# A one-hot window of 80 columns per tile in place of 144 columns per pair of tiles, in a graph kernel's segment sum

## The diff under test

Each of the eight tiles gets its own window of 80 nodes (WIN = 80). The comparison writes 8 x 80 columns in place of 8 x 144, the matmuls have 80 columns and no longer accumulate over two tiles, and there are eight additions of 3 x 80 columns in place of four of 3 x 144. VectorE reads eight window starts in place of four ahead of the first addition. `radial` now stands after addition 1, `basis` after addition 3, and additions 4 to 7 follow. The two reductions over pairs in `windows` become one copy. WIN is also the limit of the branch for further windows.

```diff
--- before.py
+++ after.py
@@ -46,7 +46,6 @@
 LMAX, WMAX = max(LENS), max(WS)
 
 G = 8
-NPAIR = G // 2
 GIN = 16 * G
 LEAD = 6
 EVEN = 8
@@ -62,8 +61,8 @@
 SRC, DST, CNT, SH = 1, 2, 3, 4
 
 FC = 3
-WIN = 144
-AGGW = NBLK * P + WIN + 8
+WIN = 80
+AGGW = NBLK * P + 152
 FAR = -(-N // WIN)
 WORK = 15300
 
@@ -162,8 +161,8 @@
         rb, rbf = sb("rb", [P, G, RBF]), sb("rbf", [P, G * RBF])
         dst_c = sb("dst_c", [P, G])
         minmax, diag = sb("minmax", [G, 2]), sb("diag", [G, 2, G])
-        win0, winmax, span4 = sb("win0", [P, NPAIR]), sb("winmax", [P, NPAIR]), sb("span4", [P, NPAIR])
-        win0_i, span_i = sb("win0_i", [P, 2, NPAIR], I32), sb("span_i", [P, 2], I32)
+        limits, span_t = sb("limits", [P, 2, G]), sb("span_t", [P, G])
+        win0_i, span_i = sb("win0_i", [P, 2, G], I32), sb("span_i", [P, 2], I32)
         dloc = sb("dloc", [P, 2, G])
 
         cnt16 = sb("cnt16", [P, G, P], BF16)
@@ -821,7 +820,7 @@
             odd = dve.value_load(plan[0:1, 2:3], min_val=0, max_val=1)
 
             sh = [recw[:, s, :, SH:SH + 4] for s in range(2)]
-            PER = 24
+            PER = 23
             before = step[0]
 
             class Steps:
@@ -891,18 +890,14 @@
             def windows(g, s, own):
 
                 dve.wait_ge(s_bc, g + 1)
-                lows = ps_x[:, 2 * P:2 * P + G].rearrange("p (q t) -> p q t", t=2)
-                highs = ps_x[:, 2 * P + G:2 * P + 2 * G].rearrange("p (q t) -> p q t", t=2)
-                own.did(v.tensor_reduce(win0[:, :], lows, AX_X, ALU.min))
-                a = own.did(v.tensor_reduce(winmax[:, :], highs, AX_X, ALU.max))
+                ends = ps_x[:, 2 * P:2 * P + 2 * G].rearrange("p (k t) -> p k t", k=2)
+                a = own.did(v.tensor_copy(limits[:, :, :], ends))
                 own.need(a)
-                a = own.did(v.tensor_tensor(span4[:, :], winmax[:, :], win0[:, :], ALU.subtract))
-                v.tensor_copy(win0_i[:, s, :], win0[:, :]).then_inc(s_win, 1)
-                v.tensor_tensor(dloc[:, s, :].rearrange("p (q t) -> p q t", t=2),
-                                recw[:, s, :, DST].rearrange("p (q t) -> p q t", t=2),
-                                win0[:, :].unsqueeze(2).broadcast_to([P, NPAIR, 2]), ALU.subtract).then_inc(s_win, 1)
+                a = own.did(v.tensor_tensor(span_t[:, :], limits[:, 1, :], limits[:, 0, :], ALU.subtract))
+                v.tensor_copy(win0_i[:, s, :], limits[:, 0, :]).then_inc(s_win, 1)
+                v.tensor_tensor(dloc[:, s, :], recw[:, s, :, DST], limits[:, 0, :], ALU.subtract).then_inc(s_win, 1)
                 own.need(a)
-                v.tensor_reduce(span_i[:, s:s + 1], span4[:, :], AX_X, ALU.max).then_inc(s_win, 1)
+                v.tensor_reduce(span_i[:, s:s + 1], span_t[:, :], AX_X, ALU.max).then_inc(s_win, 1)
 
             def messages(g, s, i, own):
                 gs, gv = gath[:, s, :, 0:MUL], gath[:, s, :, MUL:C].rearrange("p t (m c) -> p t m c", m=3)
@@ -946,7 +941,7 @@
 
 
 
-                dve.wait_ge(s_add, NPAIR * g + NPAIR + 2)
+                dve.wait_ge(s_add, G * g + G + 2)
                 dve.sem_inc(s_far, 1)
                 with dve.Fori(1, FAR) as k:
                     with dve.If(span >= WIN * k):
@@ -959,13 +954,13 @@
                         one_hot(s).then_inc(s_wdve, 1)
                         dve.wait_ge(s_wdve, 3 * turn + 3)
                         v.tensor_copy(hot16[:, :, :], hot[:, s, :, :]).then_inc(s_whot, 1)
-                        for q in range(NPAIR):
+                        for q in range(G):
                             start = dve.value_load(win0_i[0:1, s, q:q + 1], min_val=0, max_val=NBLK * P)
-                            dve.wait_ge(s_wsum, NPAIR * turn + q + 1)
-                            dve.wait_ge(s_wadd, NPAIR * turn + q + 1)
+                            dve.wait_ge(s_wsum, G * turn + q + 1)
+                            dve.wait_ge(s_wadd, G * turn + q + 1)
                             add_window(q, start).then_inc(s_wadd, 1)
                         dve.reg_add(far_turns, far_turns, 1)
-                dve.wait_ge(s_wadd, NPAIR * dve.snap(far_turns) + 1)
+                dve.wait_ge(s_wadd, G * dve.snap(far_turns) + 1)
                 dve.sem_inc(s_far, 1)
 
             def one_hot_of(g, s):
@@ -974,9 +969,9 @@
                 one_hot(s).then_inc(s_hot, 1)
 
             def add_sum(g, s, q, start):
-                dve.wait_ge(s_sum, NPAIR * g + q + 1)
-
-                dve.wait_ge(s_add, NPAIR * g + q + 2)
+                dve.wait_ge(s_sum, G * g + q + 1)
+
+                dve.wait_ge(s_add, G * g + q + 2)
                 add_window(q, start).then_inc(s_add, 1)
 
             own = Steps(before)
@@ -1019,16 +1014,14 @@
                 if following:
                     windows(g + 1, 1 - s, own)
                     one_hot_of(g + 1, 1 - s)
-                start = [dve.value_load(win0_i[0:1, s, q:q + 1], min_val=0, max_val=N - 1) for q in range(NPAIR)]
-
-                add_sum(g, s, 0, start[0])
-                if ahead:
-                    radial(g + 2, s, i + 1, own)
-                add_sum(g, s, 1, start[1])
-                if ahead:
-                    basis(g + 2, s, own)
-                add_sum(g, s, 2, start[2])
-                add_sum(g, s, 3, start[3])
+                start = [dve.value_load(win0_i[0:1, s, q:q + 1], min_val=0, max_val=N - 1) for q in range(G)]
+
+                for q in range(G):
+                    add_sum(g, s, q, start[q])
+                    if ahead and q == 1:
+                        radial(g + 2, s, i + 1, own)
+                    if ahead and q == 3:
+                        basis(g + 2, s, own)
                 span = dve.value_load(span_i[0:1, s:s + 1], min_val=0, max_val=N)
                 with dve.If(span >= WIN):
                     far_windows(g, s, span)
@@ -1043,7 +1036,7 @@
             def last_half(i, s, own, following=True):
 
                 half(i, s, own, ahead=False, following=following)
-                dve.wait_ge(s_add, NPAIR * (2 * i + s) + NPAIR + 2)
+                dve.wait_ge(s_add, G * (2 * i + s) + G + 2)
                 dve.sem_inc(s_settled, 1)
 
             edge_loop(dve, "turns_dve", loops_n, turn, s_far)
@@ -1205,14 +1198,10 @@
                 pe.wait_ge(s_diag, g + 1)
                 mm(ps_x[:, 2 * P:2 * P + 2 * G], ones[0:G, :], diag[:, :, :], start=True, stop=True).then_inc(s_bc, 1)
 
-            def pair_sum(q, s):
+            def tile_sum(q, s):
                 for c in range(2):
-                    for t in range(2):
-                        mm(ps_s[q % 2][:, c, :], msg[:, 2 * q + t, P * c:P * (c + 1)], hot[:, s, 2 * q + t, :],
-                           start=(t == 0), stop=(t == 1))
-                for t in range(2):
-                    last = mm(ps_s[q % 2][:, 2, :], cnt16[:, 2 * q + t, :], hot16[:, 2 * q + t, :], start=(t == 0), stop=(t == 1))
-                return last
+                    mm(ps_s[q % 2][:, c, :], msg[:, q, P * c:P * (c + 1)], hot[:, s, q, :], start=True, stop=True)
+                return mm(ps_s[q % 2][:, 2, :], cnt16[:, q, :], hot16[:, q, :], start=True, stop=True)
 
             far_turns = pe.alloc_register("far_turns_pe")
             pe.reg_mov(far_turns, 0)
@@ -1222,11 +1211,11 @@
                     with pe.If(span >= WIN * k):
                         turn = pe.snap(far_turns)
                         pe.wait_ge(s_whot, turn + 2)
-                        for q in range(NPAIR):
+                        for q in range(G):
                             if q >= 2:
 
-                                pe.wait_ge(s_wadd, NPAIR * turn + q)
-                            pair_sum(q, s).then_inc(s_wsum, 1)
+                                pe.wait_ge(s_wadd, G * turn + q)
+                            tile_sum(q, s).then_inc(s_wsum, 1)
                         pe.reg_add(far_turns, far_turns, 1)
 
             radial_mlp(0, 0, True)
@@ -1245,10 +1234,10 @@
                 pe.wait_ge(s_msgc, 2 * g + 2)
                 pe.sem_inc(s_pe, 1)
                 span = pe.value_load(span_i[0:1, s:s + 1], min_val=0, max_val=N)
-                for q in range(NPAIR):
-
-                    pe.wait_ge(s_add, NPAIR * g + q + 1)
-                    pair_sum(q, s).then_inc(s_sum, 1)
+                for q in range(G):
+
+                    pe.wait_ge(s_add, G * g + q + 1)
+                    tile_sum(q, s).then_inc(s_sum, 1)
                 with pe.If(span >= WIN):
                     far_windows(span, s)
                 pe.sem_inc(s_pe, 1)
```

## The computation

```python
rbf = cut * rbf                       # cut is 0 where the distance d > 6
h = silu(rbf @ fc_w1 / sqrt(8)); h = silu(h @ fc_w2 / sqrt(64))
w00, w01, w10, w11 = split(h @ fc_w3 / sqrt(64), 4, axis=1)
gs, gv = l1_s[edge_src], l1_v[edge_src]
msg_s = concatenate([w00*gs*sh0, o11], axis=1)          # 64 values
msg_v = concatenate([o01, o10], axis=1)                 # 64 x 3 values
agg_s = segment_sum(msg_s, edge_dst) / cnt
agg_v = segment_sum(msg_v, edge_dst) / cnt
l2_s, l2_v = agg_s @ lin2_ws * a * inv2, einsum(agg_v, lin2_wv) * a * inv2
alpha = tanh(agg_s @ alpha_w * a * inv2)
out = x + concatenate([sc_s + alpha * l2_s, sc_v + alpha * l2_v])
```

## The kernel as it stood

| | |
|---|---|
| time, median of 3 | 697.17 us (690.76 to 698.22) |
| the profiled execution | 699.22 us, span 697.5 us |
| busy: TensorE matmul / weight load | 440.7 us (63%) / 345.5 us (50%) |
| busy: VectorE / ScalarE / GpSimd | 451.9 us (65%) / 193.9 us (28%) / 418.1 us (60%) |
| mean granted TensorE clock | 0.803 |
| chain that ended last | GpSimd 28%, TensorE 21%, issue 20%, VectorE 17%, ScalarE 7%, DMA 4% |

### One profiled run, no edit

How to read it: one execution, slowest core, us unless ns; L and a number is a source line. 1 busy time by engine, 2 the same in 40 slices (tenths; PEclk the granted TensorE clock), 3 DMA queues, 4 the chain that set the end, 5 groups by cost and what they waited for, 6 DMA issues and landing times.

```text
span 697.5 us, 9026 instructions
## 1 busy us (share of the span) xinstructions
PE 440.7 (63%) x2170; PEld 345.5 (50%) x2170; DVE 451.9 (65%) x1309; ACT 193.9 (28%) x479; POOL 418.1 (60%) x442
## 2 busy tenths in 40 slices
PE   1747994454077776887756747565668755567485
PEld 0436774332056654665535535444546534555485
DVE  6888788237377777777766565656666665565445
ACT  3412667212023333333330322333022232122200
POOL 3078773407045767677777777777777777774000
PEclk9999998655578879768996886969785889767798
DMA  9941332901001111111111111111111111111024
GB/s 218 312 81 18 70 68 55 293 24 34 6 25 38 28 44 28 38 29 25 21 36 35 35 28 25 24 32 37 38 31 27 23 31 37 37 32 35 3 58 131
DMA packets 45116, 38.20 MB, mean 55 GB/s; under 512 B 21563, under 2 KB 40984, under 8 KB 44684
## 3 DMA queue, kind: packets, MB, share of 16 engines
q1 hardware_dynamic: 31564, 17.16, 10.2%
q0 software_dynamic: 12800, 13.95, 10.0%
q10 hardware_dynamic: 694, 6.43, 2.8%
HBM read 23.74 MB, written 13.63 MB: 54 GB/s over the span
## 4 chain that ended last, share of the span: by engine, by line
POOL 28%; PE 21%; issue 20%; DVE 17%; ACT 7%; DMA 4%; DVEq 2%; ACTq 0%; POOLq 0%; SPq 0%
POOL rec_st L440 16%; POOL work L445 12%; PE ps L1211 6%; PE ps L1280 3%; DVE big L1010 2%; PE ps L1200 2%; PE ps L1194 2%; ACT work L608 2%; PE ps L1191 2%; DMA rec_st<-rec_tab,ids_g 2%; DVEq L1022 1%; PE ps L1148 1%; PE ps L1151 1%; DVE work L926 1%; DVE work L768 1%
## 5 line engine op out<-in xcount | busy, mean ns | idle before, releaser
L445 POOL DMA_INDIRECT work<-l_tab,src_g x200 | 197.4, 987 | 128.3 <-DVE src_g L847 70.4
L1211 PE MATMUL ps<-work 128*128 128x144 f32 x800 | 158.2, 356 | 111.8 <-DVE big L940 59.2
L1211 PEld LDWEIGHTS ps<-work 128*128 128x128 f32 x800 | 137.5, 242 | 120.3 <-DVE big L940 65.2
L440 POOL DMA_INDIRECT rec_st<-rec_tab,ids_g x152 | 153.9, 1013 | 46.4 <-issue 45.4
L940 DVE TENSOR_TENSOR big<-big,ps 128x432 f32 x100 | 60.3, 603 | 54.4 <-PE ps L1214 39.8
L452 POOL DMA_INDIRECT rec_st<-rec_tab,ids x48 | 60.3, 1255 | 44.9 <-DVE ids L792 30.5
L1200 PE MATMUL ps<-w,work 128*128 128x256 f32 x200 | 71.9, 522 | 17.2 <-ACT work L624 17.2
L1200 PEld LDWEIGHTS ps<-w,work 128*128 128x128 f32 x200 | 49.9, 262 | 54.8 <-ACT work L624 45.9
L616 ACT ACTIVATE sinv<-frac 128x64 f32<-128x64 f32 x25 | 6.4, 256 | 224.7 <-DVE frac L859 224.7
L608 ACT ACTIVATE work<-work,recw 128x128 f32<-128x128 f32 x200 | 60.8, 389 | 8.9 <-DVEq L1047 8.9
L1194 PE MATMUL ps<-work,w 128*128 128x512 f32 x50 | 37.8, 847 | 17.2 <-ACT work L622 17.2
(11 more groups left out here) (173 smaller groups left out, 758.0 us busy)
## 6 DMA issues: line engine op xcount, KB each, us to landing
rec_tab<-big ACTq DMA_DIRECT2D x1, 4200.0 KB
work<-l_tab,src_g POOLq DMA_INDIRECT x200
base<-in_x SPq DMA_DIRECT2D x4, 768.0 KB, 9.6
l_tab<-lsb SPq DMA_DIRECT2D x12, 256.0 KB, 2.3
out_x<-base SPq DMA_DIRECT2D x6, 448.0 KB
rec_st<-rec_tab,ids_g POOLq DMA_INDIRECT x152, 2.3
big<-in_edge_attr SPq DMA_DIRECT2D x1, 2100.0 KB
rec_tab<-big ACTq DMA_DIRECT2D x1, 1400.0 KB
```

The source lines that it names most:

```text
L440: po.indirect_dma_start(rec_st[:, s, REC * t:REC * t + REC], None, rec_tab, bass.IndirectOffsetOnAxis(ids_g[:, s, t:t + 1], 0)).then_inc(s ...
L445: po.indirect_dma_start(gath[:, s, t, :], None, l1_tab, bass.IndirectOffsetOnAxis(src_g[:, s, t:t + 1], 0)).then_inc(s_gat[s], 16)
L1211: mm(ps_s[q % 2][:, c, :], msg[:, 2 * q + t, P * c:P * (c + 1)], hot[:, s, 2 * q + t, :], start=(t == 0), stop=(t == 1))
```

## Timing with the edit

Change in run time: +17.1%.

With the change the kernel takes 812.76 us (810.39 to 816.43, 4 runs) against 694.37 us (690.76 to 698.22, 4 runs) before: a ratio of 1.171, 95% interval 1.162 to 1.180. (The page before has the median of its first three runs, 697.17 us.) The profiled execution took 811.66 us, its span is 809.9 us, and TensorE's mean granted clock is 0.641 (0.803 before).

A forecast was written before the change was run, and what follows sets the result against it. The chain through VectorE, TensorE and ScalarE, 17.05 us plus 4.6, was to bound the loop at about 21.5 us a group, above GpSimd's 20.0. To 697 us this added 47 us, plus 4 in the last groups: 748 us, range 718 to 775.

The forecast's parts named there:

- What sets the pace: Group loop: GpSimd's 16 gathers take 20.0 us a group; the chain through VectorE, TensorE and ScalarE needs 17.05 us.
- 3 us of slack: Group loop before the change: the room of the 17.05 us chain under GpSimd's 20.0 us a group.
- The loads: VectorE's queue before the first addition: eight window starts, not four, 0.6 us apart, delay that addition by 2.4 us.
- Additions and their order: Around the basis part: two more additions of some 0.4 us; tiles 6 and 7 waiting for additions 4 and 5, 1.5 to 1.8 us.
- the forecast's 21.5: Group loop: the chain's predicted period after the change, about 21.5 us, above GpSimd's 20.0.
- The step that failed: Chain's period per group: added costs of together 4.6 us bring it from 17.05 to about 21.5 us.
- The tail: End of the kernel: the last groups add about 4 us.
- its 47 us up to there: Up to group 23's sum: 22 periods from the first sum at 195 us give 668 us, against 621 before.
- the narrower matmul: TensorE's sums: the number of weight loads stays, so narrower matmuls gain at most 1 us a group.

## Review

### Why the prediction had the direction right and the size wrong

The forecast was 748 us, from 718 to 775; the kernel took 812.76 us. The main cause: the change makes the chain through VectorE, TensorE and ScalarE longer, from 17.0 to 23.9 us a group, past the 20.0 us that GpSimd's 16 gathers take. Three costs add up to that: 2.6 us for four more register loads in front of the first addition, 2.9 us for TensorE at its lower clock behind sums of 80 columns, and 1.4 us for eight additions in their new order. With four loads alone (the odd tiles' own window starts left out) the changed kernel took 745.65 us, 67 us less than 812.76. With sums of 144 columns alone, over the same 80-column one-hot and with the same eight loads, it took 768.66 us, 44 us less. With both it took 704.99 us, 108 us less and 1.6% above the kernel before. As ratios to the kernel before these are 1.171 for the change, 1.075, 1.106 and 1.016. Loads and clock are therefore nearly all of the loss that can be taken back; the additions' 1.4 us fit under GpSimd once the others are gone. Taken out alone they might have saved some 30 us, by an estimate from 1.4 us in 22 periods, and no run shows it.

Point by point:

- **What sets the pace.** The forecast read that GpSimd's own issue, 20.0 us a group, set the pace, with 3 us of slack under it. That held. When four spare loads were added to the kernel before, its first addition came 2 us later, and the kernel lost only 2.1% (709.8 us), since the chain's period of 18.7 us still fitted under 20.0.
- **The loads.** The forecast put four more loads at 0.6 us each, 2.4 us. The first addition moved from 2.78 to 5.24 us after the comparison where VectorE's queue was the limit before, so 2.46 us. Halving the loads took the period from 23.9 to 21.3 us. The Trainium skill, "DMA: Bandwidth & Descriptors", section "Latency and other measured facts", gives a `tensor_load` a floor of about 600 ns. The trace agrees with that as a pitch, 0.61 us from the start of one to the start of the next; the instruction itself shows 0.30 us.
- **Additions and their order.** The forecast said that tiles 6 and 7 would hold the MLP's transposes up behind the basis part, and that loads and order together would cost 4.6 us (its terms as given add up to between 4.3 and 5.0). With the clock brought back by wide sums, eight loads and eight additions give a period of 21.0 us in the groups in which VectorE does not pause at the turn of its loop, against the forecast's 21.5. So this part was sized well. With four loads and wide sums the period is about 18.4 us in groups that wait for nothing else, so additions and order are 1.4 us of it.
- **The step that failed.** The forecast made the new period as 17 us plus 4.6. That leaves the time behind the transposes as it was, with the MLP as fast as before, and it gave no reason: TensorE's clock is in none of its terms. From the transposes to the next comparison the chain took 8.9 us before (236.25 to 245.18) and 11.3 us after (419.01 to 430.34). Those 2.4 us in each group are the missing term, and the period was 23.9 us and not 21.5. Over 22 groups this makes 52 us, and 748 + 52 = 800 us. (The lower clock's other 0.5 us lie within the sums, where the forecast expected a small gain.)
- **The tail.** The forecast gave the last groups 4 us. From the 23rd comparison to the end, the span took 79.3 us before and 92.8 us after: 13.5 us more. It also read the start of group 23's sum in the kernel before as 621 us, where the trace has 618, so its 47 us up to there should have been 50. These two make nearly all of the rest, some 13 us.
- **The reason for the clock.** The forecast booked the narrower matmul as a saving of at most 1 us. The obvious suspect for the lower clock is the 4.3 us in which TensorE stands still between the second and the third tile's sum. It is not that. With most of that time filled with matmuls nobody needed, the clock was 1.00 through it and fell to 0.50 during the narrow sums that follow, and the kernel still took 804.36 us. With four loads TensorE never stood still for more than 2.2 us between the first comparison and the 23rd, and still the clock was 0.50 in the 4 us behind the transposes in all 23 groups. With four loads and sums of 144 columns it stood still for 2.5 us or more in most groups and for up to 4.8 us, and the clock there was 0.88 or more in all 23. With eight loads and 144 columns it was 1.00 in all 23. So the width of the sums' matmuls decided whether the MLP had its clock. How width does that inside the chip stays open.
- **A cost that stayed hidden.** With the MLP at full clock the kernel with eight loads took 768.66 us and not 748. In nine groups, where VectorE's loop turns, it starts its next work 3.5 us or more after its last addition, in place of 0.9, and the period there is 23.4 us in place of 21.0. That is some 22 us in all, which the forecast has no term for. In the changed kernel the slow MLP covers this pause. With four loads it is gone but for two turns; why it comes with the longer loop was not tested.

Windows of one group in the changed kernel: us, then busy us and count of TensorE's matmuls, its weight loads, VectorE, ScalarE and GpSimd, then the granted clock.

```profile
406.37:408.37 2.00, 1.22 (x10) 1.06 (x10) 0.82 (x1) 0.00 (x0) 1.39 (x3) 1.00 0.03 2
408.37:410.37 2.00, 0.00 (x0) 0.00 (x0) 0.00 (x0) 0.00 (x0) 1.70 (x2) 0.63 0.07 4
410.37:412.37 2.00, 0.31 (x2) 0.31 (x2) 0.63 (x2) 0.00 (x0) 0.14 (x1) 0.50 0.04 2
412.37:414.37 2.00, 1.89 (x10) 1.64 (x9) 1.93 (x13) 0.40 (x2) 0.69 (x1) 0.50 0.11 18
414.37:416.37 2.00, 1.85 (x9) 1.85 (x10) 1.68 (x8) 0.05 (x1) 1.39 (x3) 0.50 0.20 53
416.37:418.37 2.00, 1.70 (x10) 1.45 (x9) 0.99 (x3) 0.00 (x0) 1.70 (x2) 0.50 0.23 66
```

And the sums of one group in the kernel before, from 228.15 us on:

```profile
230.15:232.15 2.00, 2.00 (x11) 1.91 (x11) 0.88 (x5) 0.00 (x0) 1.39 (x3) 0.50 0.04 2
232.15:234.15 2.00, 2.00 (x11) 1.91 (x11) 1.89 (x11) 0.45 (x2) 1.62 (x2) 0.50 0.08 4
234.15:236.15 2.00, 2.00 (x16) 1.95 (x16) 1.84 (x7) 0.00 (x0) 1.46 (x2) 0.83 0.06 4
236.15:238.15 2.00, 1.63 (x14) 1.17 (x11) 1.10 (x4) 0.27 (x1) 1.39 (x3) 1.00 0.07 3
```

Before, in this group, the sums of 144 columns ran without a gap at the lower clock, and it came up just ahead of the MLP; behind the transposes it was 0.83 or more in 17 of 23 groups. After, the clock falls in the idle time (1.00, 0.63, 0.50), and it does not come back in the sums behind. The Trainium skill, "TensorE: Matmul & The Clock Gate", section "Part 1: The HAM clock gate", says that the throttled state is the default and that activity releases it. The kernel before agrees, where the clock rose behind dense sums. Busy time in the profile does not tell the cases apart, though: with four loads the narrow sums filled 3.47 of 3.50 us and the clock stayed at 0.50, while more columns in the same instructions brought it back and made the kernel 44 us faster.

### What to carry to other kernels

Splitting work into more, smaller pieces multiplies what each piece costs in front of it. Count the register loads on the queue of the engine that must act first: here each is 0.61 us, whatever the size of the window that it finds. Before you book a narrower matmul as a saving, look at what runs behind it and at the granted clock there, as a stretch of wide matmuls may be what brings the clock up for the part that sets the time. Where one engine hides another chain, add up all the costs against the slack: 2 us of loads alone cost 2.1% here, and all the costs together 17%. And when an experiment takes one cost away, see whether another that it had hidden comes to light, as the pause at the turn of the loop did.

### What the hardware showed that was not expected

- Matmuls of 144 columns in place of 80, with the same instructions and weight loads and the first addition at the same time, took the mean clock of the span from 0.641 to 0.741 and the time from 812.76 to 768.66 us, although the extra columns are of no use.
- A row of the profile can show TensorE busy without the clock rising: in the run with four loads, the narrow sums fill 3.47 of 3.50 us at a clock of 0.50, and the MLP after them runs at 0.53.
- In the run with the filled stall a full clock did not last through the narrow sums. It was 1.00 until 412 us and 0.50 from 414 us on, within sums 2 to 7, with waits of some 1.2 us between them.
- In the changed kernel VectorE is idle for 3.5 us or more at nine turns of its loop. With four loads in place of eight it is idle for about 1 us at most turns.
